# Step orders of a fused transformer kernel: four hand-merged queue orders replaced by finer ones, with named PSUM banks

## The chip, the cores and the metric

The kernel runs on the 8 cores of one Trainium2 chip. Each core works on its own four sequences, and the cores exchange nothing. The metric is the device time in microseconds of the slowest core. Engine names follow the profile: PE is TensorE (PEld its weight loads), ACT is ScalarE, DVE is VectorE, POOL is GpSimd, SP is SyncE, which issues the transfers.

## The reference

x is 32 sequences of 128 tokens with 512 features, float32; a core has 4 of them. Two blocks follow one another, and four stages can be told apart:

```
# block 0, conditioned by silu(cond); a layernorm before each stage
norm = layernorm(x) * (1 + scale) + shift             # shift, scale, gate from silu(cond) @ ada_w
x    = x + gate_msa * mask * (gelu(norm @ ssm_w1) @ ssm_w2 + gelu(norm @ bwd_w1) @ bwd_w2)   # stage SSM
x    = x + gate_mlp * (gelu_tanh(norm' @ ff_w1) @ ff_w2)                                     # stage FF
# block 1, conditioned by cond
q, k, v = norm'' @ wq, wk, wv ; 16 heads of 32
x    = x + softmax(q k^T / sqrt(32)) v @ wo                                                  # stage ATT
x    = x + gelu(norm''' @ w1) @ w2                    # w1 is 512 x 2048                       stage FFN
```

(Biases are left out here.) The reference is in float32. The kernel multiplies in a rounded format (fp32r) and splits each weight and each activation into a rounded part HI and a rest LO; a product is the sum of HI·HI, HI·LO and LO·HI.

## The kernel before

**Tiles and stages.** The four sequences are four tiles of 128 tokens; tiles 0 and 1 are half 0, tiles 2 and 3 half 1. A feed-forward stage is cut into hidden chunks of 128: chunks 0 to 7 are SSM for half 0, 8 to 15 SSM for half 1, 16 to 31 FF in the same way, 32 to 63 FFN in two turns of 8 chunks for each half. Chunk g takes one weight slot i (128 columns of the first matrix, 128 rows of the second).

**Steps.** Every engine runs a list of steps strictly in order; a step waits on semaphores for what it needs.
- `m1 g` (PE, 12 matmuls of 256 columns) fills a PSUM bank; `gelu g` (ACT) writes the rounded h and, into the same bank, the exact one; `split_h g` (DVE) writes the rest of h; `m2 g` (PE, 6 matmuls of 512 columns) adds into the PSUM tensor `wide`. h is a ring of H_RING entries, so `gelu g` also waits for `m2` of g - H_RING.
- `hi i` (ACT) rounds a staged weight slot and `lo i` (POOL) takes its rest; the staging buffer (5 units of 512 KB, filled by SP in the order of STREAM) is free again after `lo`. A weight slot is one of 10, so `hi i` waits for the last reader of slot i - 10.
- At a stage change, for each tile: `finish` (DVE) adds the stage's result to x, `stats` (DVE), `rstd` (POOL), `normalise` (ACT, writes `xhat`), `turn` (PE, four transposes into a bank), `modulate` (ACT or DVE, in place), `x_hi` and `x_lo` (DVE) write the two parts of the turned tile.
- The conditioning needs `ada` (PE, one step multiplies four staged units), `ada_rows` (DVE), `ada_turn` (PE) and `table` (DVE). The two gates go through DRAM: SP stores them after the second `ada` and spreads them over the partitions of `probs` and `probsT`, from where `finish` of SSM and FF reads them.
- Attention has `kq` 0 to 15 (8 for each half), `scores` (two steps a tile), `max`, `exp`, `invert`, `divide` (POOL) for each group of four heads, `turn_probs` (PE, one step a tile, 16 transposes), `copy_turned` (two of four on each of ACT and DVE), `v`, `weigh`, `out_hi`, `out_lo`, `proj`.

**What sets the order.** Four lists written out by hand: PE_ORDER, ACT_ORDER, DVE_ORDER and POOL_ORDER. In a feed-forward stage they are loops with insertions: PE takes `m1 g+2` and then `m2 g` (LEAD 2; LEAD_FFN 3 in FFN), ACT and DVE follow one chunk at a time. The loops end at chunk 31, and attention's part is written out.

**Banks.** Four PSUM banks serve every PE step that isn't `m2`, `scores` or `turn_probs`. They are given out round-robin in the order of PE_ORDER: a step takes bank `BANK_AT % 4` and waits until whoever took that bank four steps of that kind earlier has been read (`take_bank`, `bank_read`).

**Names the change touches.** H_RING = 3, `xhat` with 2 entries (`normalise n` waits for `turn n-2`), `first_product` (m1; HI·HI and LO·HI alternate over k, then HI·LO), `second_product` (m2), `turn_probs`, `round_x` (x_hi), `modulated`, `copy_turned`.

Of the kernel before, what the change touches and what calls it, by code (L numbers as in the profile page):

```python
# [114 lines left out]
PE_AFTER = {0: [("turn", 2)], 4: [("turn", 3), ("ada", 1)], 6: [("ada", 2)], 8: [("ada_turn", 2)], 11: [("turn", 4), ("turn", 5)],  # L115
            19: [("turn", 6)], 20: [("ada", 3), ("turn", 7)], 21: [("ada_turn", 3)], 24: [("ada", 4)], 26: [("turn", 8)],
            28: [("turn", 9)], 34: [("turn", 15)]}
PE_ORDER = [("ada_start", 0), ("ada", 0), ("turn", 0), ("ada_turn", 0), ("turn", 1), ("m1", 0), ("m1", 1)]
for _g in range(30):
    PE_ORDER += [("m1", _g + LEAD), ("m2", _g)] + PE_AFTER.get(_g, [])  # L120
PE_ORDER += [("m2", 30), ("m2", 31), ("ada_turn", 4), ("kq", 0), ("kq", 1), ("kq", 2), ("kq", 3), ("kq", 4), ("kq", 5), ("kq", 6),
             ("turn", 10), ("turn", 11), ("scores", 0), ("kq", 7), ("scores", 1), ("kq", 8), ("v", 0), ("kq", 9), ("v", 1),
             ("turn_probs", 0), ("kq", 10), ("scores", 2), ("scores", 3), ("weigh", 0), ("kq", 11), ("kq", 12), ("proj", 0),
             ("kq", 13), ("kq", 14), ("turn_probs", 1), ("kq", 15), ("scores", 4), ("scores", 5), ("weigh", 1), ("v", 2),
             ("turn", 12), ("proj", 1), ("turn_probs", 2), ("v", 3), ("turn", 13), ("weigh", 2), ("scores", 6), ("scores", 7),
             ("proj", 2), ("m1", 32), ("m1", 33), ("m1", 34), ("turn_probs", 3), ("m1", 35), ("weigh", 3), ("turn", 14), ("m2", 32),
             ("proj", 3)]
# [6 lines left out]

ACT_ORDER = [("silu", 0), ("normalise", 0), ("normalise", 1), ("hi", 0), ("modulate", 1), ("hi", 1), ("hi", 2), ("hi", 3), ("gelu", 0), ("hi", 4), ("gelu", 1),
             ("hi", 5), ("hi", 6)]
ACT_AFTER = {0: [("normalise", 2)], 1: [("normalise", 3)], 3: [("hi", 7)], 9: [("normalise", 4), ("normalise", 5)], 11: [("hi", 8), ("hi", 9)], 12: [("modulate", 5), ("hi", 10), ("hi", 11)],
# [765 lines left out]
```

## Time and profile before

| | |
|---|---|
| median of 3 runs | 321.39 us (321.15 to 321.79) |
| the profiled execution, its own time | 323.14 us |
| its span on the slowest core (core 7) | 321.6 us |
| spans of the eight cores | 315.7 to 321.6 us |
| PE busy | 277.3 us, 86% |
| PE weight loads | 239.6 us, 75% |
| ACT, DVE, POOL busy | 148.9, 128.5, 135.5 us |
| transfers | 37.94 MB, mean 118 GB/s |

PE is busy most of the span; the question for each stretch is what PE waits for when it isn't. A wait of another engine costs nothing by itself. The profile's granted clock (PEclk) says at which of its two levels PE ran: 1.00 is 2.4 GHz, 0.5 is 1.2 GHz, and a slice between them is a mixture.

### The profile page before, as it was taken

How to read it: one execution, taken by the hardware profiler on the slowest of the kernel's cores; microseconds unless marked ns; L12 is line 12 of the kernel's file. 1: busy time of each engine (PE TensorE's matmuls, PEld its weight loads, DVE VectorE, ACT ScalarE, POOL GpSimd, SP SyncE). 2: the span in 40 equal slices, each digit the busy share in tenths (PEclk: the TensorE clock that was granted, in tenths of full speed). 3: DMA queues.
4: the chain of work that ended last, by engine and by line, in shares of the span. 5: the costliest groups of instructions: out<-in, count | busy, mean ns of one | idle time of the engine just before them, and what ended most of it. 6: DMA issues, size and time to landing. Idle time of an engine off the chain costs nothing.

```text
span 321.6 us, 6014 instructions; the slowest of 8 cores (315.7 to 321.6 us)
## 1 busy us (share of the span) xinstructions
PE 277.3 (86%) x1992; PEld 239.6 (75%) x1992; DVE 128.5 (40%) x305; ACT 148.9 (46%) x358; POOL 135.5 (42%) x102
## 2 busy tenths in 40 slices
PE   1555889998999999989999984996299999999995
PEld 0254777797987878889788963885288999999994
DVE  1261414184275665574744446552414121111312
ACT  1348241218764337334679773493323266342221
POOL 0259451014856137909366961098211484520000
PEclk9999599999999999999999998699779999999999
DMA  6999626698844869602112320003120320000101
GB/s 174 326 271 235 210 66 205 218 249 174 315 155 130 204 239 277 197 4 72 61 44 89 116 84 1 1 7 137 57 65 0 132 65 3 0 0 3 65 2 65
DMA packets 11438, 37.94 MB, mean 118 GB/s; under 512 B 1408, under 2 KB 1680, under 8 KB 11152
## 3 DMA queue, kind: packets, MB, share of 16 engines
q1 hardware_dynamic: 11408, 37.55, 38.6%
q8 instruction: 17, 0.28, 0.4%
q14 instruction: 13, 0.11, 0.1%
HBM read 36.48 MB, written 1.06 MB: 117 GB/s over the span
## 4 chain that ended last, share of the span: by engine, by line
PE 61%; DVE 9%; ACT 9%; issue 8%; DMA 6%; POOL 4%; SPq 1%; DVEq 1%; ACTq 0%; POOLq 0%
PE banks L406 31%; PE wide L478 23%; DMA staging<-stream_dram 6%; ACT probs L635 4%; PE banks L439 3%; POOL weights L822 2%; PE banks L419 2%; DVE banks L673 1%; PE wide L541 1%; DVE bn L661 1%; DVE wide L753 1%; ACT banks L616 1%; ACT h L615 1%; DVE xn L686 1%; POOL rstd L816 1%
## 5 line engine op out<-in xcount | busy, mean ns | idle before, releaser
L406 PE MATMUL banks<-xn,weights 128*128 128x256 f32 x960 | 132.6, 291 | 14.5 <-DVE h L690 6.4
L406 PEld LDWEIGHTS banks<-xn,weights 128*128 128x128 f32 x960 | 126.6, 197 | 22.9 <-issue 19.0
L822 POOL TENSOR_TENSOR weights<-staging,weights 128x1024 fp32r<-128x1024 f32 x40 | 95.1, 2392 | 61.6 <-ACT weights L587 61.6
L478 PE MATMUL wide<-weights,h 128*128 128x512 f32 x384 | 100.4, 400 | 0.1
L478 PEld LDWEIGHTS wide<-weights,h 128*128 128x128 f32 x384 | 69.8, 193 | 12.2 <-issue 0.3
L615 ACT ACTIVATE h<-banks,consts 128x256 fp32r<-128x256 f32 x64 | 30.2, 472 | 84.6 <-PE wide L478 47.4
L690 DVE TENSOR_TENSOR h<-banks,h 128x256 fp32r<-128x256 f32 x64 | 27.1, 423 | 94.0 <-ACT banks L616 94.0
L587 ACT ACTIVATE weights<-staging 128x1024 fp32r<-128x1024 f32 x40 | 41.8, 1061 | 17.5 <-DMA staging<-stream_dram 12.3
L816 POOL TENSOR_TENSOR rstd<-var_eps,neg_half 128x1 f32<-128x1 f32 x16 | 8.8, 549 | 59.3 <-DVE var_eps L665 59.3
L594 ACT ACTIVATE xhat<-x_tiles,centre,rstd 128x512 f32<-128x512 f32 x16 | 13.0, 816 | 33.7 <-POOL centre L818 33.7
L616 ACT ACTIVATE banks<-banks,consts 128x256 f32<-128x256 f32 x64 | 28.3, 442 | 0.0
L841 POOL TENSOR_TENSOR probs<-probs,inv 128x512 f32<-128x512 f32 x16 | 16.6, 1040 | 27.2 <-DVE inv L789 27.2
L673 DVE TENSOR_SCALAR banks<-banks,tables 128x128 f32<-128x128 f32 x52 | 17.7, 411 | 25.5 <-PE banks L419 25.4
L635 ACT ACTIVATE probs<-wide,negmax 128x128 f32<-128x128 f32 x64 | 22.8, 411 | 3.4 <-DVE negmax L779 3.4
L439 PE MATMUL banks<-staging,silu 128*32 128x256 f32 x96 | 8.3, 466 | 10.7 <-ACT silu L580 5.9
L419 PE MATMUL banks<-consts,xhat 128*128 128x128 f32 x64 | 11.1, 304 | 6.2 <-ACT xhat L594 6.2
L635 ACT ACTIVATION_READ_ACCUMULATOR probs<-wide,negmax 128x1 f32 x64 | 16.0, 250 | 0.0
L419 PEld LDWEIGHTS banks<-consts,xhat 128*128 128x128 f32 x64 | 8.3, 156 | 9.8 <-issue 9.0
L406 PE MATMUL banks<-weights,oT 128*128 128x512 f32 x48 | 12.4, 408 | 3.1 <-DVE h L690 1.7
L439 PEld LDWEIGHTS banks<-staging,silu 128*32 128x32 f32 x96 | 2.7, 119 | 14.9 <-issue 14.1
L406 PEld LDWEIGHTS banks<-weights,oT 128*128 128x128 f32 x48 | 9.0, 195 | 5.8 <-issue 4.1
L661 DVE BATCH_NORM_STATS2 bn<-x_tiles 128x6 f32<-128x512 f32 x16 | 11.0, 689 | 4.8 <-DMA x_tiles<-x_dram 4.6
(54 smaller groups left out, 186.5 us busy)
## 6 DMA issues: line engine op xcount, KB each, us to landing
staging<-stream_dram SPq DMA_DIRECT2D x60, 512.0 KB, 5.0
x_tiles<-x_dram SPq DMA_DIRECT2D x4, 256.0 KB, 8.7
probs<-gate_rows SPq DMA_DIRECT2D x1, 1024.0 KB, 7.4
probsT<-gate_rows SPq DMA_DIRECT2D x1, 1024.0 KB, 12.6
out_dram<-x_tiles SPq DMA_DIRECT2D x4, 256.0 KB, 2.1
bias_rows<-ssm_b_dram SPq DMA_DIRECT2D x1, 256.0 KB, 6.1
bias_rows<-bwd_b_dram SPq DMA_DIRECT2D x1, 256.0 KB, 9.3
bias_rows<-ff_b_dram SPq DMA_DIRECT2D x1, 256.0 KB, 13.4
```

The source lines that it names most:

```text
L406: done = nc.tensor.matmul(target, lhs, rhs, start=first and s == 0, stop=last and s == len(steps) - 1)
L419: last = nc.tensor.transpose(target[:, k * P:(k + 1) * P], xhat[:, n % 2, k * P:(k + 1) * P], ident)
L439: last = nc.tensor.matmul(target[unit * COND_COLS:(unit + 1) * COND_COLS, 0:HALF_D], (silu if p <= ADA_FF else cond)[:, k, :], weight[:, u ...
L478: return nc.tensor.matmul(wide[:, HALF_TILES * half + tile, :], h[:, g % H_RING, a, tile * P:(tile + 1) * P], slot(i, b)[:, D:2 * D], star ...
L587: nc.scalar.activation(slot(i, HI), staged(STREAM_AT["w", i]), ACT.Copy).then_inc(hi_done, 1)
L615: nc.scalar.activation(h[:, g % H_RING, HI, :], bank("m1", g)[:, 0:HTOK], function, bias=bias).then_inc(hhi_done, 1)
L616: nc.scalar.activation(bank("m1", g)[:, HTOK:2 * HTOK], bank("m1", g)[:, 0:HTOK], function, bias=bias).then_inc(act_done, 1)
L635: last = nc.scalar.activation(probs[:, j, m, :], wide[:, j, m * P:(m + 1) * P], ACT.Exp, bias=negmax[:, j, m:m + 1], accum_out=rowsum[:, j ...
L673: last = nc.vector.tensor_scalar(part, part, tables[:, stage, 1, k, tile:tile + 1], tables[:, stage, 0, k, tile:tile + 1], ALU.mult, ALU.add)
L690: nc.vector.tensor_tensor(h[:, g % H_RING, LO, :], bank("m1", g)[:, HTOK:2 * HTOK], f32(h[:, g % H_RING, HI, :]), ALU.subtract).then_inc(h ...
L822: nc.gpsimd.tensor_tensor(slot(i, LO), staged(STREAM_AT["w", i]), f32(slot(i, HI)), ALU.subtract).then_inc(lo_done[1], 1)
L841: nc.gpsimd.tensor_tensor(probs[:, j, :, :], probs[:, j, :, :], inv[:, j, :].unsqueeze(2).to_broadcast([P, KC, P]), ALU.mult).then_inc(pro ...
```

## The change

The four orders become four strings of steps (`step:n`, for PE steps that take a bank `step:n@bank`). Steps become finer, and the orders differ almost everywhere:

- `m1` can be split into `m1_start` (HI·HI, which needs only the rounded weights and the rounded x) and the rest; within `m1` the matmuls are now ordered HI·HI, then LO·HI, then HI·LO. `m2` becomes `m2_start` (h's HI part) and `m2` (its LO part). `ada` becomes one step for each staged unit, `turn_probs` one step for each group of four heads.
- H_RING goes from 3 to 4, `xhat` from 2 to 4 entries. PE may run up to six `m1` steps between two `m2` steps.
- The bank of a step is chosen in the string, and the step waits for the last user of that bank.
- `x_hi` runs on either engine: 8 of 16 on ACT (0, 1, 2, 6, 7, 8, 12, 13). Of the `modulate` steps 10 of 16 are on ACT (before: 3), of `copy_turned`, now `copy`, 4 of 16 (before: 8).
- All `lo` steps are on POOL, as before; STREAM, the order of SP's transfers, is the same.
- Added waits: a `copy` into `probsT` waits for `weigh` of the tile before, `out_hi` for `proj` of the tile before, `ada_rows` from p = 2 on for an `ada_turn`.

```diff
-LEAD = 2
-LEAD_FFN = 3
-H_RING = 3
+H_RING = 4
+XHATS = 4
...
+PE_STEPS = """
+ada:0@0 ada:1 turn:0@1 ada:2 turn:1@2 ada:3 ada_turn:0@3 m1_start:0@0 m1:0 m1:1@3 m1:2@1 m2_start:0 m2:0 m2_start:1 m2:1 m2_start:2 m1:3@2 m1:4@0 m2:2
+m2_start:3 m2:3 ada:4@3 m2_start:4 m2:4 ada:5 m1:5@1 m1:6@2 ada:6 ada:7 ada:8@0 m1:7@1 ada:9 turn:2@3 turn:3@2 ada:10 m2_start:5 m2:5 m2_start:6 m2:6
+m1_start:8@1 m2_start:7 m1:8 m1:9@3 m1:10@2 m1:11@1 m1:12@3 m1:13@2 m2:7 m2_start:8 ada:11 m2:8 m2_start:9 m2:9 m2_start:10 m2:10 m2_start:11 m1:14@0
+m1:15@1 ada_turn:2@3 m2:11 turn:4@2 m2_start:12 turn:5@0 m2:12 m2_start:13 m2:13 m2_start:14 m2:14 m1_start:16@3 m1:16 m1:17@1 m1:18@2 m1:19@0
...
+m2:26 m2_start:27 m2:27 m2_start:28 m2:28 m2_start:29 m2:29 m2_start:30 m2:30 kq:0@3 m2_start:31 m2:31 kq:1@1 kq:2@0 kq:3@2 kq:4@3 kq:5@1 kq:6@0
+kq:7@2 scores:0 turn:10@3 scores:1 turn:11@1 v:0@0 v:1@2 turn_probs:0 kq:8@3 kq:9@1 turn_probs:1 kq:10@0 turn_probs:2 turn_probs:3 kq:11@2 scores:2
+scores:3 kq:12@3 kq:13@1 weigh:0@0 kq:14@2 turn_probs:4 turn_probs:5 turn_probs:6 kq:15@3 turn_probs:7 proj:0@0 scores:4 weigh:1@1 scores:5 v:2@2
+proj:1@3 turn_probs:8 v:3@0 turn_probs:9 turn_probs:10 turn:12@1 turn_probs:11 turn:13@2 weigh:2@3 scores:6 scores:7 m1_start:32@0 m1:32 m1:33@1
+m1:34@2 proj:2@3 turn_probs:12 turn_probs:13 m1:35@3 turn_probs:14 turn_probs:15 m1:36@0 m2_start:32 weigh:3@1 turn:14@2 m2:32 m1:37@3 proj:3@1
+m1:38@0 m1:39@2 m2_start:33 m2:33 m2_start:34 turn:15@1 m2:34 m2_start:35 m2:35 m2_start:36 m2:36 m1_start:40@3 m1:40 m1:41@0 m1:42@1 m1:43@2 m1:44@3
...
+ACT_STEPS = """
+silu:0 normalise:0 normalise:1 hi:0 modulate:0 hi:1 x_hi:0 x_hi:1 hi:2 hi:3 gelu:0 hi:4 gelu:1 gelu:2 hi:5 hi:6 gelu:3 hi:7 gelu:4 normalise:2 gelu:5
+normalise:3 gelu:6 gelu:7 modulate:2 x_hi:2 gelu:8 gelu:9 gelu:10 hi:8 gelu:11 hi:9 gelu:12 gelu:13 gelu:14 normalise:4 normalise:5 gelu:15 modulate:5
...
+gelu:30 gelu:31 hi:22 hi:23 hi:24 kq:0 hi:25 kq:1 kq:2 kq:3 kq:4 normalise:10 kq:5 normalise:11 kq:6 kq:7 modulate:10 exp:0 exp:1 exp:2 exp:3 kq:8
+kq:9 kq:10 copy:2 hi:26 kq:11 hi:27 exp:4 exp:5 exp:6 exp:7 out_hi:0 kq:12 copy:6 kq:13 kq:14 hi:28 hi:29 kq:15 out_hi:1 exp:8 exp:9 exp:10 exp:11
+normalise:12 hi:30 normalise:13 hi:31 copy:11 x_hi:12 x_hi:13 out_hi:2 exp:12 exp:13 exp:14 exp:15 gelu:32 copy:14 gelu:33 gelu:34 gelu:35
+normalise:14 out_hi:3 modulate:14 gelu:36 hi:32 hi:33 normalise:15 gelu:37 modulate:15 gelu:38 gelu:39 gelu:40 gelu:41 gelu:42 gelu:43 gelu:44 hi:34
...
+DVE_STEPS = """
+bq:0 stats:0 stats:1 ada_rows:0 table:0 modulate:1 stats:2 stats:3 x_lo:0 x_lo:1 split_h:0 split_h:1 split_h:2 split_h:3 split_h:4 split_h:5
+ada_rows:1 split_h:6 split_h:7 modulate:3 x_hi:3 x_lo:2 x_lo:3 split_h:8 split_h:9 split_h:10 finish:0 finish:1 ada_rows:2 split_h:11 stats:4 stats:5
...
+invert:8 values:2 invert:9 finish:9 copy:8 invert:10 stats:13 invert:11 values:3 copy:9 copy:10 modulate:12 modulate:13 x_lo:12 x_lo:13 max:12 max:13
...
+POOL_STEPS = """
+neg_half:0 rstd:0 rstd:1 lo:0 lo:1 lo:2 lo:3 lo:4 lo:5 lo:6 lo:7 rstd:2 rstd:3 add_b2:0 lo:8 lo:9 rstd:4 rstd:5 lo:10 lo:11 lo:12 lo:13 lo:14 lo:15
+rstd:6 rstd:7 lo:16 lo:17 rstd:8 rstd:9 bias:8 bias:9 lo:18 lo:19 lo:20 lo:21 lo:22 lo:23 lo:24 rstd:10 rstd:11 lo:25 bias:10 bias:11 divide:0
+divide:1 divide:2 divide:3 lo:26 lo:27 divide:4 divide:5 divide:6 divide:7 lo:28 lo:29 rstd:12 divide:8 divide:9 divide:10 rstd:13 divide:11 lo:30
+bias:12 bias:13 lo:31 divide:12 divide:13 divide:14 divide:15 rstd:14 bias:14 rstd:15 lo:32 lo:33 bias:15 lo:34 lo:35 lo:36 lo:37 lo:38 lo:39
...
+TAKERS = list(BANK_OF)
+USER_BEFORE = {step: [s for s in TAKERS[:n] if BANK_OF[s] == BANK_OF[step]][-1:] for n, step in enumerate(TAKERS)}
...
-            def first_product(g):
+            def first_start(g):
+
                 stage, half, c, i = chunk(g)
                 target = take_bank("m1", g)
                 if is_first_chunk(g):
...
+                products(target[:, 0:HTOK], [(slot(i, HI)[:, k * P:(k + 1) * P], tokens(half, HI, k)) for k in range(KC)], first=True)
...
+                products(target, [(slot(i, LO)[:, k * P:(k + 1) * P], tokens(half, HI, k)) for k in range(KC)])
                 if is_first_chunk(g):
                     pe.wait_ge(xn_ready, BPC * stage + HALF_TILES * (half + 1))
...
+                products(target, [(slot(i, HI)[:, k * P:(k + 1) * P], tokens(half, LO, k)) for k in range(KC)], last=True).then_inc(m1_done, 1)
```

## Rows read from the trace of the kernel before

**Rows 1.** Windows: us, PE, PEld, DVE, ACT, POOL busy, PEclk, DMA share, GB/s.
```profile
34.00:60.00 26.00, 24.74 (x185) 20.18 (x184) 9.63 (x25) 6.66 (x14) 7.24 (x6) 0.91 0.48 151
60.00:87.50 27.50, 26.25 (x169) 23.42 (x169) 13.20 (x32) 14.59 (x27) 10.50 (x8) 1.00 0.89 247
87.50:137.80 50.30, 48.97 (x348) 41.52 (x347) 30.46 (x74) 24.11 (x45) 27.74 (x20) 1.00 0.65 198
137.80:231.50 93.70, 75.94 (x686) 66.50 (x684) 49.09 (x113) 56.98 (x186) 49.70 (x42) 0.95 0.18 57
...
137.80:166.30 28.50, 26.84 (x215) 24.38 (x213) 17.42 (x43) 15.89 (x49) 15.07 (x13) 1.00 0.13 38
...
239.90:312.20 72.30, 72.18 (x465) 65.43 (x463) 15.01 (x35) 28.66 (x60) 21.60 (x10) 1.00 0.09 30
```

**Rows 2.** Timeline of PE, 20 to 44 us: start, duration, what, idle before.
```profile
20.92 4.93 PE L406 MATMUL banks<-xn,weights 128*128 128x256 f32 x24 [3.56 <-DVE xn L680]
...
33.48 1.09 PE L419 MATMUL banks<-consts,xhat 128*128 128x128 f32 x4 [3.77 <-ACT xhat L594]
34.22 2.91 PE L406 MATMUL banks<-xn,weights 128*128 128x256 f32 x12
36.93 2.38 PE L478 MATMUL wide<-weights,h 128*128 128x512 f32 x6
39.15 1.59 PE L406 MATMUL banks<-xn,weights 128*128 128x256 f32 x12
40.57 1.55 PE L478 MATMUL wide<-weights,h 128*128 128x512 f32 x6
41.96 1.59 PE L406 MATMUL banks<-xn,weights 128*128 128x256 f32 x12
```

**Rows 3.** Timeline of PE, 201 to 237 us.
```profile
201.27 1.94 PE L560 MATMUL banks<-probsT,values 128*32 128x128 f32 x32 [4.70 <-DVE xn L686]
203.14 2.09 PE L541 MATMUL wide<-keys_queries 32*128 32x128 f32 x32
...
216.81 1.08 PE L560 MATMUL banks<-probsT,values 128*32 128x128 f32 x32 [0.77 <-ACT probsT L642]
...
222.68 2.99 PE L406 MATMUL banks<-weights,oT 128*128 128x512 f32 x12 [1.70 <-DVE h L690]
231.46 2.90 PE L406 MATMUL banks<-xn,weights 128*128 128x256 f32 x12 [5.78 <-DVE h L690]
234.15 2.72 PE L478 MATMUL wide<-weights,h 128*128 128x512 f32 x6
```

**Rows 4.** Groups of instructions: busy, mean ns, idle before.
```profile
L822 POOL TENSOR_TENSOR weights<-staging,weights 128x1024 fp32r<-128x1024 f32 x40 | 95.1, 2392 | 61.6 <-ACT weights L587 61.6
L642 ACT ACTIVATE probsT<-wide 128x512 f32<-128x512 f32 x8 | 4.5, 600 | 2.2 <-PE wide L548 2.2
```

**Rows 5.** Timeline of all engines: a modulate on DVE and ACT, lo 2, hi 5, two inverts.
```profile
17.11 1.37 DVE L673 TENSOR_SCALAR banks<-banks,tables 128x128 f32<-128x128 f32 x4
17.52 1.48 ACT L603 ACTIVATE banks<-banks,tables 128x128 f32<-128x128 f32 x4 [1.21 <-PE banks L419]
...
24.13 2.38 POOL L822 TENSOR_TENSOR weights<-staging,weights 128x1024 fp32r<-128x1024 f32 x1 [1.66 <-ACT weights L587]
...
30.85 1.06 ACT L587 ACTIVATE weights<-staging 128x1024 fp32r<-128x1024 f32 x1 [0.79 <-DMA staging<-stream_dram]
...
161.42 0.18 DVE L789 RECIPROCAL inv<-rowsum 128x4 f32<-128x4 f32 x1 [0.60 <-ACT probs L635]
...
162.82 0.18 DVE L789 RECIPROCAL inv<-rowsum 128x4 f32<-128x4 f32 x1 [1.22 <-ACT probs L635]
```

**Rows 6.** The stream's transfers, from issue to landing, min, median, max.
```profile
DMA to landing us min/median/max: 3.3/5.0/20.4
```

**Rows 7.** Timeline of all engines: finish 11, after proj 3, and normalise 15.
```profile
225.85 0.69 DVE L768 TENSOR_TENSOR x_tiles<-banks,x_tiles 128x512 f32<-128x512 f32 x1 [3.42 <-PE banks L406]
...
229.16 0.81 ACT L594 ACTIVATE xhat<-x_tiles,centre,rstd 128x512 f32<-128x512 f32 x1 [8.19 <-POOL centre L818]
```

More of the change, by code:

```diff
@@ L109, in y_order @@
     return 2 * (2 if stage == FFN else stage) + half
[L115 to L127, printed above, removed]
@@ L128 @@
-for _g in range(33, CHUNKS):
-    PE_ORDER += ([("m1", _g + LEAD_FFN)] if _g + LEAD_FFN < CHUNKS else []) + [("m2", _g)] + PE_AFTER.get(_g, [])
-BANKS = 4
[L134 to L142, printed above, removed]
@@ new lines @@
+gelu:60 gelu:61 gelu:62 gelu:63
+"""
+DVE_STEPS = """
+bq:0 stats:0 stats:1 ada_rows:0 table:0 modulate:1 stats:2 stats:3 x_lo:0 x_lo:1 split_h:0 split_h:1 split_h:2 split_h:3 split_h:4 split_h:5
+ada_rows:1 split_h:6 split_h:7 modulate:3 x_hi:3 x_lo:2 x_lo:3 split_h:8 split_h:9 split_h:10 finish:0 finish:1 ada_rows:2 split_h:11 stats:4 stats:5
+split_h:12 split_h:13 split_h:14 table:2 modulate:4 split_h:15 x_hi:4 x_lo:4 x_hi:5 x_lo:5 split_h:16 split_h:17 finish:2 finish:3 stats:6 split_h:18
+split_h:19 stats:7 split_h:20 split_h:21 split_h:22 ada_rows:3 table:3 x_lo:6 split_h:23 ada_rows:4 table:4 x_lo:7 finish:4 finish:5 stats:8
@@ new lines @@
+split_h:24 split_h:25 stats:9 split_h:26 split_h:27 x_lo:8 split_h:28 split_h:29 x_hi:9 x_lo:9 split_h:30 split_h:31 finish:6 finish:7 stats:10
+stats:11 max:0 modulate:11 x_hi:10 x_hi:11 max:1 max:2 invert:0 max:3 x_lo:10 x_lo:11 invert:1 values:0 values:1 copy:0 invert:2 invert:3 copy:1
+copy:3 max:4 max:5 max:6 max:7 invert:4 invert:5 invert:6 copy:4 copy:5 invert:7 out_lo:0 copy:7 finish:8 stats:12 max:8 out_lo:1 max:9 max:10 max:11
+invert:8 values:2 invert:9 finish:9 copy:8 invert:10 stats:13 invert:11 values:3 copy:9 copy:10 modulate:12 modulate:13 x_lo:12 x_lo:13 max:12 max:13
@@ new lines, with steps @@
+"""
+def steps(text):
+    order, bank_of = [], {}
+    for word in text.split():
+        word, _, bank = word.partition("@")
+        step, _, n = word.partition(":")
+        order.append((step, int(n)))
+        if bank:
+            bank_of[step.removesuffix("_start"), int(n)] = int(bank)
+    return order, bank_of
+PE_ORDER, BANK_OF = steps(PE_STEPS)
+ACT_ORDER, DVE_ORDER, POOL_ORDER = (steps(text)[0] for text in (ACT_STEPS, DVE_STEPS, POOL_STEPS))
+BANKS = 4
+TAKERS = list(BANK_OF)
+USER_BEFORE = {step: [s for s in TAKERS[:n] if BANK_OF[s] == BANK_OF[step]][-1:] for n, step in enumerate(TAKERS)}
@@ L208, in cond_seq_kernel, with shared @@
+def shared(step, n):
+    return tuple(sum(s == step and i <= n for s, i in order) for order in (DVE_ORDER, ACT_ORDER))
 def cond_seq_kernel(nc, t, out):
@@ L396, in take_bank @@
             def take_bank(step, n):
-                at = BANK_AT[step, n]
-                if at >= BANKS:
-                    pe.wait_ge(*bank_read(*BANK_ORDER[at - BANKS]))
-                return banks[:, at % BANKS, :]
+                for before in USER_BEFORE[step, n]:
+                    pe.wait_ge(*bank_read(*before))
+                return bank(step, n)
             def products(target, steps, first=False, last=False):
@@ L799, in out_low @@
                                         f32(oT[:, HI, :, :].rearrange("p k t -> p (k t)")), ALU.subtract).then_inc(out_ready, 1)
[L801 removed]
+            work = {"bq": scale_bq, "stats": stats, "modulate": modulate, "x_hi": round_x, "x_lo": rest_of_x, "split_h": split_h, "ada_rows": take_rows,
                     "table": table, "finish": finish, "values": add_value_bias, "max": row_max, "invert": invert,
[L803 removed]
+                    "copy": copy_turned, "out_lo": out_low}
             for step, n in DVE_ORDER:
```

212 lines of the change are left out of this document (88 added, 124 removed), and 3 rows, old and new, of the table ACT_AFTER.

## The prediction

> **What bounds the kernel now.** I read the clock and span of the cores first (core 7 is the slowest; no die stands out), then PE's busy time by stretches, then PE's own timeline at each place where it stops, and last the engine that it stopped for.
>
> PE is busy 86% of the span, and which share of the rest can be had differs by stretch [rows 1]. Between 239.9 and 312.2 us it is busy 72.18 of 72.30 at full clock: nothing can be won there. Starts of 39.15, 40.57 and 41.96 give one chunk's price: an m1 takes 1.42 us and an m2 1.39 [rows 2]. Elsewhere PE stands still: 1.26 us in 34 to 60 (and 3.77 just ahead of it [rows 2]), 1.25 and 1.33 in 60 to 137.8, and 17.76 in 137.8 to 231.5, attention and its two borders [rows 1]. Of these 17.76, three waits hold 12.18: 4.70, 1.70 and 5.78 [rows 3]. What is ahead of 33 us (conditioning, first tiles, transfers) and the tail after the last m2 have an unchanged chain.
>
> The clock adds to it. After the waits of 3.56, 3.77, 4.70 and 5.78 PE ran at the lower of its levels (1.2 GHz), seen in durations: an m1 took 2.91 and 2.90 instead of 1.59, an m2 2.38 and 2.72 instead of 1.55, a weigh 1.94 instead of 1.08 [rows 2, 3]. After shorter waits it did not fall: 137.8 to 166.3 has 1.66 us of them and stays at 1.00 [rows 1].
>
> So the bound is PE in order, and what it loses is heads of its queue that wait for a result while later steps are ready. The new orders change just that; the same matmuls run, of the same shape.
>
> **A: SSM's first half.** The order before has turn 2 right after m2 0, and PE stood 3.77 us for its xhat, then 1.26 for an x_lo (the idle share of 34 to 60 [rows 1]). The new order puts turns 2 and 3 behind m1 7. What is late next is POOL's lo at 2.39 us each [rows 4], now back to back. lo 2 ends at 26.5, as in its row [rows 5], whose start is set by the landing of its unit; then lo 3 at 28.9, lo 4 at 31.3, lo 5 at 34.3 (its hi ends at 31.9 after a wait for its unit [rows 5]), lo 6 at 36.7, lo 7 at 39.1. PE, walked step by step at the prices above, comes to m1 3 at 31.3, m1 4 at 32.7, m1 5 at 37.6 and m1 6 at 39.0, each after its lo. At some 41.4 it comes to ada:8, whose unit goes into the buffer that lo 7 frees at 39.1 and takes 3.3 to 5.0 us to land [rows 6]: a new wait of 1.0 to 2.7, I take 1.7. Gone are 3.77 + 1.26, and the low clock behind them: 1.32 (m1) + 0.83 (m2). 5.03 + 2.15 - 1.7 = **5.5 us**. Ends: 7.2 without the new wait; 2.5 if the new wait grows to a gap of 3.7 with a low clock behind it (1.0 more).
>
> m1_start 0 needs both rounded tiles, of which ACT now does both, behind hi 1: about 21.0 where the row has 20.92 [rows 2]. Between 0 and 1 us later, but lo 2 at 26.5 holds PE anyway: nothing. So too for x_lo 0 and 1, now behind stats 2 and 3.
>
> **B: 60 to 137.8.** 2.58 us of waits [rows 1]. At such a change two `finish`, `stats`, `rstd` and `normalise` run in a chain: 4.1 us from attention's one-instruction finish to the end of normalise [rows 7], 5 more finish instructions of 0.69 each by its first row, and some 1.2 for what DVE has between them: 8.8. The new order puts between m2 7 and turn 4: 3 whole m2, a start of one, 2 m1, and the rests of two m2, 8.9 us by the prices above, with an ada step and an ada_turn on top. That covers the chain barely. Between 2.6 gained and 2 lost; I take **1.0**, as the walk shows no wait and chains this close will show some.
>
> **C: attention and its borders.** 17.76 of waits. Low clock: m1 1.31, m2 1.17, weigh 0.86, and the scores behind it about the same 0.86: 4.2. Together 21.96. The new order, walked from kq 0 with 1.42 a kq, 1.40 an exp (inverts at 161.42 and 162.82 [rows 5]), 2.39 a lo:
> - 5.78 us: gelu 35 stood on ACT behind normalise 15, which needs proj 3, its finish, stats and rstd (225.85 to 229.97 [rows 7]), and m1 36 needed its bank. Now gelu 35 and 36 come ahead of normalise 15, and PE has m1 38, m1 39, m2 33 and a start behind proj 3, 5.2 us, before it needs turn 15. Gone.
> - 4.70: weigh 2 had to take a bank that turn 13 held until x_lo 13. Now it takes bank 3 from proj 1, read long before. Gone; in its place weigh 2 waits for copy 11, which ACT reaches behind hi 30, normalise 13 and hi 31 (hi 30 waits for v 3): 1.2 us.
> - exp 4 now stands behind hi 26, which waits for kq 11, and divide 4 behind lo 26 and 27 on POOL (4.8 us). turn_probs 5 and 6 come on PE a little before their divides: 2.7 us.
> - The small waits before were 17.76 - 12.18 = 5.6. The walk shows none of them, but it has no semaphore latency, so I keep half: 2.8.
> 21.96 - 1.2 - 2.7 - 2.8 = **15.3**. Ends: 21.9 with none left; 7.2 if each of the four tiles' divides leaves what tile 1's do (4 x 2.7 instead of 2.7).
>
> **The engines that get more.** ACT gets 7 more modulates (1.48 each [rows 5]) and 8 roundings, and loses 4 copies. A rounding on ACT has no row; the nearest is the copy of the same size out of PSUM, 600 ns [rows 4] (ends: 370, a quarter of the modulate above, and 810, a normalise of the same size [rows 7]: 2 us either way, off PE's path). 10.4 + 4.8 - 2.4 = 12.8 us more, on an engine busy 57 of 93.7 us in its fullest stretch [rows 1]. It lies beside PE, hidden by the m1 that run ahead (up to 6, 8.5 us); without that cover each modulate ahead of a gelu costs its 1.48. The waits added (copy for weigh, out_hi for proj, ada_rows for ada_turn) are for steps that PE's order has long passed: 0, and never a gain; if weigh were late, its tile's copies and all exps behind them on ACT would wait with it. HI·LO's new place in m1 keeps 12 matmuls: 0. SP's order is unchanged; SP now passes the store of the gates at about 43, as the second group of ada steps is earlier, so finish 0 won't wait for them.
>
> **Sum.** 5.5 + 1.0 + 15.3 = 21.8. Against the profiled execution's 323.14 (span 321.6 and 1.5 around it) this gives 301.3; the median of the runs is 1.75 lower, **299.6 us**. Everything gone would be 7.2 + 2.6 + 21.96 = 31.7, or 289.7.
>
> **The clock, by row and by rule.** In the rows only waits from 3.56 us up had a slow stretch behind them, and my new waits are below 2.8, so I charge nothing. The Trainium skill, "TensorE: Matmul & The Clock Gate", section "A second HAM failure mode: psum-queue depth-cycling", tells of a kernel that cycled through PSUM banks and in which many short idles were enough to swing the clock. By that rule this change, which cuts attention's waits into more and shorter ones, would not get its clock back. The row of 137.8 to 166.3 speaks against it here. By row C is 15.3, by rule it loses the clock's 4.2 and pays more: rival 3.
>
> **Rivals.**
> 1. *The walk is right to the step*: small waits vanish too. 299.6 - 2.8 - 1.6 and some of A's 1.7 gives 294. For it: every head in the new order was free in the walk except the four named. Against: the slack at many is below 1 us. Chance 0.20.
> 2. *Attention is bound by exp, divide and turn_probs.* ACT's 16 exps take 22.4 us, with kq, hi and the new modulates between them, and POOL has lo 30, two biases and lo 31 (7.4 us) ahead of divide 12. C falls to 7.2: 299.6 + 8.1 = 307.7. For: ACT is busy 57 and POOL 50 of a stretch that shrinks from 94 to 78. Against: PE has m1 32 to 36 to fill with. Chance 0.18.
> 3. *Short waits pull the clock down.* A fall costs about 2.2 us (weigh 0.86, scores 0.86, part of proj). If it comes at each of 6 steps of attention: 13 on top, 313. Against: 1.00 in 137.8 to 166.3. Chance 0.03.
> 4. *Slower than before: POOL's lo ahead of rstd.* rstd 2, 6, 10 and the divides stand behind runs of 5, 6, 7 and 2 + 2 lo. If lo comes at the pace of landings (one unit per 5.0 us [rows 6] instead of 2.39), each run takes 2.6 us more per lo: 22 x 2.6 = 57, of which PE's lead hides some 5 for each of 5 runs: 32 lost against the 21.8 won, 332. It decides from a unit every 4.5 us on (22 x 2.13 - 25 = 21.8). Against: five buffers are in flight, and 34 to 60 us shows a DMA share of 0.48 [rows 1]. Chance 0.03.
>
> **Chances.** Main case, 296 to 303 for itself: 0.54. Rivals 0.20, 0.18, 0.03, 0.03; no change 0.02. What can be told from no change is 0.2%. Faster 0.95, same 0.01, slower 0.04. The range for 8 in 10 takes half of rival 1 and most of rival 2 (0.54 + 0.10 + 0.15): 293 to 309.
>
> **What would show it.** In the changed kernel's trace PE should idle under 2 us between 26 and 40 us; have one wait of 1 to 3 us on a DMA in an ada step; no granted clock below 0.9 after 30 us; waits of turn_probs for POOL of 2 to 3 us around kq 15 and one on ACT's copy at weigh 2; PE idle after m2 6 and up to the last m2 of 9 to 14 us in all; ACT busy about 162 us, DVE about 116. The prediction is wrong if a single wait above 3 us is left in attention, if rstd or divide stands behind a lo whose unit hasn't landed, or if gelu waits for m2 while banks are full.

## The result, and the profile after

The changed kernel takes **297.32 us** (median of four runs, 296.98 to 297.64) beside 321.27 us for the kernel before in the same comparison (320.53 to 321.79): a ratio of 0.9256, 95% interval 0.9234 to 0.9278. It is 23.95 us faster; 299.6 had been predicted. In some executions of every kernel here the cores of one die run at a lower clock and take some per cent longer; times and rows of this text are from the other executions, or from the other die.

The profiled execution took 296.98 us, its span is 295.4 us on core 0 (all cores 292.5 to 295.4). The page of it, first the busy times, then the row of the clock and the engines of the chain that ended last:

```profile
PE 271.2 (92%) x1992; PEld 233.7 (79%) x1992; DVE 115.4 (39%) x273; ACT 161.1 (55%) x390; POOL 135.5 (46%) x102
...
PEclk9999999999999999999999999999999999999999
...
PE 82%; DMA 6%; ACT 4%; issue 3%; POOL 2%; DVE 1%; SPq 1%; DVEq 0%; ACTq 0%; POOLq 0%
```

The reader is to see that PE runs the same number of matmuls, is busy for 92% of the span instead of 86%, and that no slice of the clock's row is below nine tenths. The span fell by 321.6 - 295.4 = 26.2 us. PE's idle time fell from 44.3 to 24.2 (20.1), and its busy time from 277.3 to 271.2 (6.1, the same matmuls at a higher clock). The profiled execution before was 1.9 us above its median and this one 0.3 below, which is the difference between 26.2 and 23.95.

PE's waits of the changed kernel, grouped by the waiting line (us in total, times, longest):

```profile
PE banks L414 <- DMA staging<-stream_dram: 10.4, 4, 6.0
PE banks L389 <- ACT xn L594: 4.3, 1, 4.3
...
PE wide L532 <- POOL probs L833: 1.8, 5, 0.4
PE banks L402 <- ACT xhat L578: 1.1, 1, 1.1
```

The first two belong to the start, which has its counterpart before the change, but for 1.69 us of the first (ada:8, below). The 4.70, 1.70 and 5.78 us of [rows 3] and the 3.77 us of [rows 2] are gone; what attention has left for POOL's divide is 1.8 us in five pieces. The windows, cut where the stages meet, which answers to [rows 1] (columns as there):

```profile
34.00:53.10 19.10, 17.41 (x140) 12.65 (x139) 5.53 (x14) 8.43 (x18) 7.01 (x7) 1.00 0.77 229
...
77.50:132.50 55.00, 53.77 (x385) 45.94 (x385) 24.42 (x62) 36.73 (x70) 33.63 (x22) 1.00 0.53 179
132.50:212.50 80.00, 77.32 (x715) 68.16 (x714) 47.27 (x103) 56.72 (x189) 50.50 (x42) 1.00 0.23 77
```

Attention and its borders took 93.7 us with 17.76 idle at a clock of 0.95 before; now it is 80.0 us with 2.68 idle at 1.00. The idle times can be compared, the lengths can't: the second window holds 715 matmuls and the first 686, since other steps now stand at the borders. The last wait of the start and the two largest behind it, in PE's timeline (start, duration, what, idle before):

```profile
21.77 7.27 PE L389 MATMUL banks<-xn,weights 128*128 128x256 f32 x36 [4.25 <-ACT xn L594]
...
45.88 0.64 PE L414 MATMUL banks<-staging,silu 128*32 128x256 f32 x8 [1.69 <-DMA staging<-stream_dram]
...
100.19 0.41 PE L424 MATMUL banks<-consts,ada_rows 128*128 128x128 f32 x2 [1.13 <-DVE ada_rows L698]
```

The second row is the new wait of ada:8 for its unit, which the prediction priced at 1.7. On the eight cores PE's waits for such units between 30 and 47 us add up to 0.6 to 1.8 us.

### The profile page after: what moved, and what is told of

Its sections match the earlier page's. It is cut to its first block, busy times and chain, and to the rows that moved or that the text cites. A ratio compares the mean times of both kernels' runs of the same rounds, so it can differ in the third digit from the quotient of the medians.

```text
span 295.4 us, 6091 instructions; the slowest of 8 cores (292.5 to 295.4 us)
## 1 busy us (share of the span) xinstructions
PE 271.2 (92%) x1992; PEld 233.7 (79%) x1992; DVE 115.4 (39%) x273; ACT 161.1 (55%) x390; POOL 135.5 (46%) x102
## 4 chain that ended last, share of the span: by engine, by line
PE 82%; DMA 6%; ACT 4%; issue 3%; POOL 2%; DVE 1%; SPq 1%; DVEq 0%; ACTq 0%; POOLq 0%
PE banks L389 44%; PE wide L451 29%; DMA staging<-stream_dram 6%; PE banks L414 3%; PE banks L402 2%; POOL probs L833 1%; PE wide L532 1%; PE wide L524 1%; PE banks L543 1%; ACT probs L624 1%; ACT weights L571 1%; POOL weights L814 1%; ACT xhat L578 1%; PE banks L424 1%; ACT banks L587 0%
## 5 line engine op out<-in xcount | busy, mean ns | idle before, releaser
L389 PE MATMUL banks<-xn,weights 128*128 128x256 f32 x960 | 124.5, 288 | 4.5 <-ACT xn L594 4.3
L389 PEld LDWEIGHTS banks<-xn,weights 128*128 128x128 f32 x960 | 121.5, 195 | 8.2 <-issue 6.1
L451 PE MATMUL wide<-weights,h 128*128 128x512 f32 x384 | 94.7, 395 | 0.0
L571 ACT ACTIVATE weights<-staging 128x1024 fp32r<-128x1024 f32 x40 | 41.4, 1063 | 19.3 <-DMA staging<-stream_dram 9.4
L414 PE MATMUL banks<-staging,silu 128*32 128x256 f32 x96 | 9.2, 470 | 10.4 <-DMA staging<-stream_dram 10.4
L587 ACT ACTIVATE banks<-banks,tables 128x128 f32<-128x128 f32 x40 | 14.8, 430 | 5.4 <-PE banks L402 3.8
L624 ACT ACTIVATION_READ_ACCUMULATOR probs<-wide,negmax 128x1 f32 x64 | 15.4, 240 | 0.0
L769 DVE TENSOR_REDUCE negmax<-wide 128x4 f32<-128x512 f32 x16 | 10.2, 679 | 7.5 <-PE wide L524 7.5
L679 DVE TENSOR_TENSOR xn<-banks,xn 128x512 fp32r<-128x512 f32 x16 | 10.7, 685 | 5.0 <-ACT xn L594 4.4
L389 PE MATMUL banks<-weights,xn 128*128 128x512 f32 x48 | 11.8, 398 | 0.0
L389 PE MATMUL banks<-weights,oT 128*128 128x512 f32 x48 | 11.7, 394 | 0.0
```

Source lines behind the costliest of these rows:

```text
L389: done = nc.tensor.matmul(target, lhs, rhs, start=first and s == 0, stop=last and s == len(steps) - 1)
L414: last = nc.tensor.matmul(target[unit * COND_COLS:(unit + 1) * COND_COLS, 0:HALF_D], (silu if p <= ADA_FF else cond)[:, k, :], weight[:, u ...
L451: return nc.tensor.matmul(wide[:, HALF_TILES * half + tile, :], h[:, g % H_RING, a, tile * P:(tile + 1) * P], slot(i, b)[:, D:2 * D], star ...
L571: nc.scalar.activation(slot(i, HI), staged(STREAM_AT["w", i]), ACT.Copy).then_inc(hi_done, 1)
L587: last = nc.scalar.activation(part, part, ACT.Identity, bias=tables[:, stage, 0, k, tile:tile + 1], scale=tables[:, stage, 1, k, tile:tile ...
L624: last = nc.scalar.activation(probs[:, j, m, :], wide[:, j, m * P:(m + 1) * P], ACT.Exp, bias=negmax[:, j, m:m + 1], accum_out=rowsum[:, j ...
```

## The experiments

The theory at the start: the gain is in the step orders alone, since each large wait was a head of PE's queue waiting for a result while later steps were ready.

### The orders, or the rings and the banks

Four kernels with the changed code. Two have the orders before, written out as strings with their round-robin banks:

```diff
-H_RING = 4        # e1 only; e2 keeps 4 and 4
-XHATS = 4
+H_RING = 3
+XHATS = 2
...
-ada:0@0 ada:1 turn:0@1 ada:2 turn:1@2 ada:3 ada_turn:0@3 m1_start:0@0 m1:0 m1:1@3 m1:2@1 ...
+ada:0@0 ada:1 ada:2 ada:3 turn:0@1 ada_turn:0@2 turn:1@3 m1_start:0@0 m1:0 m1:1@1 m1:2@2 m2_start:0 m2:0 turn:2@3 ...
```

> The changed program, but its four step lists are those of the kernel before, with its round-robin banks, its share of engines, 3 entries for h and 2 for xhat. What stays of the change: m1's matmuls as HI-HI, LO-HI, HI-LO, the added waits, signals per finer step. Theory (all of the gain is in the orders): 321.3 us within 1. Rival (m1's new matmul order or the finer signals gain by themselves): 2 us or more below 321.

> As e1, but with 4 entries for h and for xhat, the orders still those of the kernel before. Theory (an engine that takes its steps in a fixed order can't use room that the order doesn't reach for): within 1 us of e1, as no wait above 0.2 us of PE in the trace before was for an entry of h or xhat. Rival (the buffers give the slack): 3 to 8 us faster than e1.

The first took 321.3 to 321.8 us in three executions and 323.2 in a fourth (ratio to the kernel before 1.0015, 0.9957 to 1.0073); the second 319.8 to 322.0, median 320.65 (0.9940, 0.9894 to 0.9986). The waits of the second kernel are those before:

```profile
PE banks L389 <- DVE h L683: 8.3, 4, 5.8
PE banks L402 <- ACT xhat L578: 6.0, 4, 3.6
...
PE banks L543 <- DVE xn L679: 4.7, 1, 4.7
```

So without the orders the split m1, the order of products inside it, the finer steps' code and four entries instead of three and two bring 1.4 us by the medians, 3.4 at the far end of the interval, and 0.7 by the mean span of a core (317.4 for 318.1).

Two more take one half of the orders each, cut at kq 0 on every engine: the new orders up to there and those before behind it, and the other way round.

```diff
 # e3: PE, from kq 0 on (ACT, DVE, POOL likewise)
-kq:0@3 m2_start:31 m2:31 kq:1@1 kq:2@0 kq:3@2 ...
+m2_start:31 m2:31 kq:0@3 kq:1@0 kq:2@1 kq:3@2 ...
 # e4: PE, up to kq 0
-ada:0@0 ada:1 turn:0@1 ada:2 turn:1@2 ada:3 ...
+ada:0@0 ada:1 ada:2 ada:3 turn:0@1 ada_turn:0@2 turn:1@3 ...
```

> New orders up to the end of FF (chunk 31 and what belongs to it), those of the kernel before from attention on; 4 entries for h and xhat. Theory (the two parts of the gain are independent, and the early one is SSM's first half and the small waits up to attention): 6 to 7 us of the gain, so about 315; PE idles less than 2 us between the first m1 and the end of the first 8 chunks, and the waits of 4.7 and 5.8 us in attention are still there with a low clock behind them. Rival (an early gain is given back where the weights or the conditioning come late for attention): above 318.

> The reverse: the orders of the kernel before up to the end of FF, new ones from attention on. Theory: 17 to 18 us of the gain of 24, so about 304, and e3's and e4's gains add up to the whole within 1 us. Rival (attention's new order only works because the early part runs ahead): above 308, with a sum of gains below 20.

New early alone: 316.5 and 317.4 us, 0.9841 (0.9793 to 0.9888), or 5.1 us of the 322.1 that the kernel before took beside it. New late alone: 301.3 to 301.5 us, 0.9359 (0.9335 to 0.9382), or 20.6 us. About 315 and 304 had been expected, so the early half was put too high and the late one too low. The two sum to 8.0% where the whole change has 7.4%, within the intervals' width. By the mean span of a core (318.1 before, 313.0 and 298.0 with one half, 293.6 with both) the halves bring some 25 us and the whole 24.5. Their waits say the same. Of new early:

```profile
PE banks L389 <- DVE h L683: 7.7, 3, 5.8
PE banks L543 <- DVE xn L679: 4.7, 1, 4.7
```

Of new late, where these two are gone and the early ones are back:

```profile
PE banks L402 <- ACT xhat L578: 4.2, 2, 3.5
...
PE wide L532 <- POOL probs L833: 2.1, 5, 0.8
```

The orders carry the gain, four fifths of it in attention.

### One step of ACT and the 5.78 us

The prediction put the 5.78 us of [rows 3] down to a gelu behind normalise 15. This kernel moves one gelu (and its split_h) back behind it:

```diff
-normalise:14 out_hi:3 modulate:14 gelu:36 hi:32 hi:33 normalise:15 gelu:37 ...
+normalise:14 out_hi:3 modulate:14 hi:32 hi:33 normalise:15 gelu:36 gelu:37 ...
-out_lo:3 x_hi:14 split_h:36 x_lo:14 finish:11 stats:15 split_h:37 ...
+out_lo:3 x_hi:14 x_lo:14 finish:11 stats:15 split_h:36 split_h:37 ...
```

> The changed kernel with one step moved: gelu 36 on ACT behind normalise 15, and split_h 36 on DVE behind stats 15. That puts back one head of a queue like the one that cost 5.78 us before. PE comes to m1 38 at the end of proj 3 and has to wait for finish, stats, rstd, normalise, gelu and split_h: 4.1 us from finish to normalise, and 1.3 behind it. Theory (one such head costs its chain, and the clock's fall behind it): a wait of 5 to 5.5 us, a granted clock below 0.8 in the 6 us behind it, 6 to 7.5 us slower than 297.3. Rival (PE has slack elsewhere that takes it up): less than 4 us slower.

It took 305.8 to 306.1 us in three executions (309.2 in a fourth; 0.9544, 0.9436 to 0.9652), 8 to 9 us more than the changed kernel. PE's timeline on the slowest core, at the end of proj 3 and after it:

```profile
208.96 2.91 PE L389 MATMUL banks<-weights,oT 128*128 128x512 f32 x12
217.66 5.46 PE L389 MATMUL banks<-xn,weights 128*128 128x256 f32 x24 [5.79 <-DVE h L683]
```

The wait is back to the hundredth (5.79 for 5.78), and with it the slow clock: 24 matmuls in 5.46 us, where 24 take 3.04 elsewhere. The windows of the same core:

```profile
212.00:219.00 7.00, 1.34 (x6) 1.37 (x7) 2.15 (x5) 3.49 (x5) 4.60 (x4) 0.84 0.08 11
219.00:226.00 7.00, 7.00 (x35) 6.47 (x34) 0.22 (x1) 0.81 (x2) 2.08 (x2) 0.67 0.40 140
```

One wait of 5.79 us costs 8 to 9, more than the 6 to 7.5 expected: a third of its price is the clock.

### Chosen banks or position alone

The prediction held that the places of the steps do the work. This kernel keeps every order and gives PE's steps from kq 0 up to the start of chunk 40 their banks round-robin:

```diff
-m1:34@2 proj:2@3 turn_probs:12 turn_probs:13 m1:35@3 turn_probs:14 turn_probs:15 m1:36@0 m2_start:32 weigh:3@1 turn:14@2 ...
+m1:34@2 proj:2@3 turn_probs:12 turn_probs:13 m1:35@0 turn_probs:14 turn_probs:15 m1:36@1 m2_start:32 weigh:3@2 turn:14@3 ...
```

> The changed kernel, with banks given out round-robin in PE's order from kq 0 to m1_start 40, the chosen ones elsewhere. Theory (what removed the 4.7 us wait is where the steps stand, as by round-robin too weigh 2 would get the bank of proj 1): 0 to 1.5 us slower than 297.3. Rival (the chosen bank is what does it): 4 us slower or more, with a single wait above 2 us at a step that takes a bank in attention.

It took 306.4, 309.0 and 309.8 us (0.9612, 0.9487 to 0.9738), and the mean span of a core is 303.3 us where the changed kernel has 293.4; the theory expected 1.5 us more at most and fell. m1 35 now wants the bank of m1 32, whose gelu stands on ACT behind tile 3's exps. PE on core 5, turn_probs 12 and 13, then m1 35:

```profile
194.42 1.03 PE L532 MATMUL wide<-consts,probs 128*128 128x128 f32 x8
198.48 2.90 PE L389 MATMUL banks<-xn,weights 128*128 128x256 f32 x12 [3.03 <-DVE h L683]
```

In the changed kernel m1 35 takes bank 3 from proj 2, and waits 0.25 us for the finish that reads it. On the same core further waits of 1.79, 1.25 and 0.78 us follow in the next steps. weigh 2 is not among them: it waits 0.64 us for its copy, as in the changed kernel. So in attention the orders and the banks are one choice: with other banks this same order gives back about 10 of its 20 us.

### Half of x's roundings on ScalarE

The first kernel has all 16 x_hi on DVE again, each just ahead of its x_lo; the second leaves only those of blocks 0 and 1 on ACT.

```diff
-silu:0 normalise:0 normalise:1 hi:0 modulate:0 hi:1 x_hi:0 x_hi:1 hi:2 ...   # ACT
+silu:0 normalise:0 normalise:1 hi:0 modulate:0 hi:1 hi:2 ...                 # e5 only
...
-finish:11 ... modulate:12 modulate:13 x_lo:12 x_lo:13 ...                    # DVE
+finish:11 ... modulate:12 modulate:13 x_hi:12 x_lo:12 x_hi:13 x_lo:13 ...    # both; likewise 2, 6, 7, 8
```

> The changed kernel, with all 16 roundings of x on DVE again, the 8 moved ones right ahead of their x_lo (x_hi 2 ahead of x_hi 3). Theory (PE is the bound, and both engines have room): within 1 us of the changed kernel's 297.3; it may even be faster at the start, where ACT's hi 1 stands ahead of two roundings. Rival (half of the roundings on ACT is what lets the chains at stage changes end in time): 2 to 5 us slower, with new waits of m1_start or kq for DVE's rounding.

> The changed kernel with x_hi on VectorE from block 2 on, and blocks 0 and 1 on ScalarE as changed. Theory (of the move of half of the roundings to ScalarE only the first two matter, since there VectorE is still at the statistics; later either engine has time): within 0.5 us of the changed kernel, 296.8 to 297.9 us. Rival (VectorE is late in the stretch of 20 to 53 us and in attention when it has these 0.687 us operations too): 299 to 300 us, as with all of x_hi on VectorE, with waits of TensorE for VectorE's xn.

Their medians are 299.98 us (0.9342, 0.9292 to 0.9391) and 299.15 us (0.9289, 0.9228 to 0.9350), beside the changed kernel's 297.3 to 297.8; the first was expected within 1 us of it. The mean span of a core says it more sharply: 293.4 us for the changed kernel in three executions, 297.1 with all x_hi on DVE, 295.3 with two left on ACT. Two waits make up the 3.7 us. PE on core 0 of the first kernel:

```profile
24.52 6.47 PE L389 MATMUL banks<-xn,weights 128*128 128x256 f32 x36 [6.59 <-DVE xn L673]
...
192.94 4.55 PE L389 MATMUL banks<-xn,weights 128*128 128x256 f32 x36 [1.39 <-DVE xn L673]
```

The first is the start: 6.59 us instead of 4.26, the same on all eight cores, since DVE comes to x_hi 0 only after stats 3. The second is m1_start 32, which needs x_hi 13 from a DVE that has just done the modulates of both tiles; it is 1.32 to 1.39 us on all eight cores, and nothing in the changed kernel. 2.33 + 1.35 = 3.7. The second kernel has only the latter, and 0.24 to 0.38 us at m1_start 24 for x_hi 7:

```profile
189.15 4.54 PE L389 MATMUL banks<-xn,weights 128*128 128x256 f32 x36 [1.38 <-DVE xn L673]
```

The theory that only the start matters missed by that wait (299.15 where 296.8 to 297.9 was expected). By these waits, of the eight moved roundings 0 and 1 together are worth 2.3 us, 12 and 13 together 1.4 and 6 and 7 some 0.3; the mean spans share the 3.7 as 1.8 for 0 and 1 and 1.9 for the others.

### Two entries for xhat

```diff
-XHATS = 4
+XHATS = 2
```

> The changed kernel with 2 entries for xhat instead of 4. Theory (the order alone makes the gain, the entries only let a normalise be issued early): within 0.5 us of the changed kernel, 296.8 to 297.9 us. Rival (ScalarE's normalises are issued so early in the new order that with 2 entries they wait for the modulates, and the exps and gelus queued behind them come late): 299 to 303 us, with waits of TensorE for ScalarE's results in attention of 1 us or more.

296.4 to 298.6 us, median 297.5 (0.9239, 0.9195 to 0.9282); the mean span of a core is 293.4, to the tenth that of the changed kernel, whose second series was this:

> The changed kernel itself, once more, beside the others on the same chip: 297.0 to 297.7 us. If it stands more than 0.5 us away, the differences under 1 us between runs on different chips are not to be read.

297.0 to 297.9 us (0.9237, 0.9202 to 0.9272). The two further entries of xhat bring nothing in these orders. With h it is otherwise: three entries can't be had under them. m1 13 takes the bank of m1 10, and with three entries gelu 10 would wait for m2 7, which stands behind m1 13 on PE, so neither would ever run. The fourth entry gains nothing by itself, but the orders need it.

### Short waits and the clock

Rival 3 said that short waits pull the clock down. This kernel lets POOL do one more operation, on a scratch tensor, ahead of divide 4:

```diff
-divide:1 divide:2 divide:3 lo:26 lo:27 divide:4 ...
+divide:1 divide:2 divide:3 lo:26 lo:27 delay:0 divide:4 ...
+            def delay(n):
+                pool.wait_ge(rows_loaded, 16 * (len(ROW_VECTORS) - 2))
+                nc.gpsimd.tensor_tensor(scratch[:, :, :], rows[:, 2:4, :], rows[:, 2:4, :], ALU.add)
```

> The changed kernel with one more instruction on POOL ahead of divide 4 (a sum of 1024 columns into a tile that nobody reads). It makes POOL late by 2.4 us where turn_probs 4 already waits 0.4. Theory: PE's wait at turn_probs 4 becomes 2.8 us, the run gets 2.4 us slower (1.5 to 2.8), and the granted clock stays at 1.00 behind that wait, as behind the waits of up to 1.7 us seen so far. Rival 1 (short waits pull the clock down): a clock below 0.95 in the 10 us behind it and over 3.5 us slower. Rival 2 (POOL isn't on the path here): under 0.5 us.

There is one time to compare, 297.7 us, 0.4 above the changed kernel's median, which one execution can't tell from nothing. The mean span of a core in it is 295.4 us, and no execution of the changed kernel has more than 294.1, so the delay does seem to reach the end; that rests on one execution. The rows say more. turn_probs 4 now waits 2.24 us for POOL instead of 0.39. Core 2:

```profile
167.66 0.63 PE L533 MATMUL wide<-consts,probs 128*128 128x128 f32 x4 [2.24 <-POOL probs L834]
168.66 0.63 PE L533 MATMUL wide<-consts,probs 128*128 128x128 f32 x4 [0.37 <-POOL probs L834]
169.66 0.63 PE L533 MATMUL wide<-consts,probs 128*128 128x128 f32 x4 [0.37 <-POOL probs L834]
```

Core 3 of the same execution, the same steps and then kq 15:

```profile
165.41 0.63 PE L533 MATMUL wide<-consts,probs 128*128 128x128 f32 x4 [2.23 <-POOL probs L834]
166.41 2.08 PE L533 MATMUL wide<-consts,probs 128*128 128x128 f32 x8 [0.37 <-POOL probs L834]
168.14 2.31 PE L390 MATMUL banks<-xn,weights 128*128 128x256 f32 x12
```

The same wait, and on core 3 eight matmuls take 2.08 us (elsewhere 1.04), with a granted clock of 0.77 in 164 to 168 us and 0.74 in the 3 us behind; core 2 shows 1.00 in both. So a wait of 2.2 us can bring the clock down and need not. A clock of 1.00 had been expected behind it.

### Five more moves

One kernel moves one or two steps at each wait that the changed kernel still has:

```diff
-turn:0@1 ada:2 turn:1@2 ada:3 ada_turn:0@3     +turn:0@1 ada:2 ada:3 turn:1@2 ada_turn:0@3
-ada:7 ada:8@0 m1:7@1 ada:9                     +ada:7 m1:7@1 ada:8@0 ada:9
-m2_start:19 ada_turn:3@0 m2:19 m2_start:20     +m2_start:19 m2:19 m2_start:20 ada_turn:3@0
-turn_probs:4 turn_probs:5 turn_probs:6 kq:15@3 +turn_probs:4 kq:15@3 turn_probs:5 turn_probs:6
-modulate:0 hi:1 x_hi:0 x_hi:1   (ACT)          +modulate:0 x_hi:0 hi:1 ; DVE: modulate:1 x_hi:1
```

> The changed kernel with five moves, one for each wait that its trace still shows: turn 1 goes behind the step ada 3; m1 7 goes ahead of ada 8 (so that the transfer ada 8 waits for has another 4 us); ada_turn 3 goes behind m2_start 20; kq 15 goes behind turn_probs 4; x_hi 0 and x_hi 1 are issued right after their own modulates. Theory (what is left of TensorE's idle time in the changed kernel is each time an order of two or three steps, and a wait that is moved away comes back nowhere): the start gains 1.0 to 1.5 us, ada 8's 1.7 us wait nearly all goes, the 1.1 us in ada_turn 3 goes, of the 1.8 us for POOL's probs some 0.7 goes: 293.5 to 295 us beside the changed kernel's 297.3. Rival (the waits are set by the amount of work of the engine behind them, so that each comes back at the next step): 296.5 to 297.5, with as much idle time of TensorE as in the changed kernel. Rival 2 (ada 8's transfer is limited by the ring and the DMA queues and its wait only moves to a later ada step): 295 to 296, with a DMA wait of over 1 us in another ada step.

It is slower than the changed kernel beside it: 300.7 to 303.9 us, median 301.6 (0.9373, 0.9317 to 0.9430), against 297.0 to 297.9. What was read off for the early moves did come. On core 0 the first m1 starts at 19.25 us, where the changed kernel's second series has 22.32; it then waits 1.32 us for x_lo 1, so that only 1.0 us of this reaches m2. The wait in ada_turn 3 is gone, that of ada:8 on this core too, and at weigh 0 it is 2.5 us ahead (159.17 against 161.68). On core 6 one ada step still waited 3.77 us for its unit and another 1.67. What went wrong is the move of kq 15. PE, core 0, from turn_probs 4 to proj 0:

```profile
162.27 0.63 PE L532 MATMUL wide<-consts,probs 128*128 128x128 f32 x4 [0.39 <-POOL probs L833]
164.12 1.67 PE L389 MATMUL banks<-xn,weights 128*128 128x256 f32 x12 [1.22 <-ACT keys_queries L617]
165.63 1.04 PE L532 MATMUL wide<-consts,probs 128*128 128x128 f32 x8
168.51 0.63 PE L532 MATMUL wide<-consts,probs 128*128 128x128 f32 x4 [1.84 <-POOL probs L833]
169.11 4.58 PE L389 MATMUL banks<-weights,oT 128*128 128x512 f32 x12
```

kq 15 wants the bank of kq 12, which ACT reads only after tile 1's 16 exps: 1.22 us. All behind kq 15 is later too, and one of them is turn_probs 5, for whose copy DVE waits with invert 7 queued behind it. DVE, core 0:

```profile
166.41 0.69 DVE L786 COPY probsT<-wide 128x512 f32<-128x512 f32 x1 [2.64 <-PE wide L532]
167.01 0.17 DVE L779 RECIPROCAL inv<-rowsum 128x4 f32<-128x4 f32 x1
```

invert 7 depends on nothing of turn_probs 5, but stands behind it; POOL's divide 7 waits for invert 7, and turn_probs 7 for the divide: 1.84 us. Then proj 0 takes 4.58 us instead of 3.01, at the lower clock. 3.45 us of waits instead of 1.12 and 1.57 of clock make 3.9; at weigh 1 the 2.5 us lead has become a lag of 1.4 (174.27 against 172.88). The rival that each wait comes back at the next step holds for this one move and not for the early ones. A kernel with the other four moves alone was not run; whether it beats 297.3 is open.

## Why the prediction was right, and where it was not

**Bound and mechanism** were right. PE in order is the bound, the gain comes from its queue's heads, and the profile after has the shape foreseen: no wait above 2.5 us outside the start, on core 0 none at all between 26 and 40 and one DMA wait in ada:8 (1.69 for 1.7), ACT 161.1 us for about 162, DVE 115.4 for about 116. A rounding on ACT, a cost without a row before, is this one:

```profile
L594 ACT ACTIVATE xn<-banks 128x512 fp32r<-128x512 f32 x8 | 4.7, 601 | 1.2 <-DVE banks L666 0.7
```

**C was too small**: 15.3 predicted, 19.3 by the profiles (21.96 less the 2.68 left), 20.6 by the kernel with only the late orders. The step that failed is what would be left over. turn_probs 4 to 6 left 1.13 us, not 2.7; weigh 2 left 0.64 for its copy, not 1.2; and of the small waits 0.9 remained, not the 2.8 that were kept as half of what there was, on no row's evidence. The walk from row to row had shown none of them and was nearer. Rival 1 was right in attention.

**A was too large**: 5.5 predicted; 4.8 by the rows of the two slowest cores, and about 3.8 by the runs. The waits went as foreseen, 5.03 to 1.69. But "between 0 and 1 us later, but lo 2 at 26.5 holds PE anyway: nothing" was wrong. Before, PE did stand for lo 2; here are m1 2 and m2 0 on core 7 before, and m2 0 on core 0 after:

```profile
26.66 1.66 PE L406 MATMUL banks<-xn,weights 128*128 128x256 f32 x12 [0.81 <-POOL weights L822]
28.16 1.55 PE L478 MATMUL wide<-weights,h 128*128 128x512 f32 x6
...
28.87 3.82 PE L451 MATMUL wide<-weights,h 128*128 128x512 f32 x16
```

Now the first m1 starts 0.85 us later (21.77 for 20.92), twelve more matmuls run slowly, that wait is gone, and m2 0 comes 0.71 us later: 3.34 + 2.15 - 0.71 = 4.8. The kernel with only the early orders gained 5.1 us, of which B has 1.35, so 3.8 is left for A. The prediction read A off core 7 alone, where turn 2 waited 3.77 us; on the eight cores of that execution it waited 1.99 to 4.01. That x_hi 0 and 1 belong to the path at the start is shown by the kernel with x_hi on DVE. That edit, which the prediction did not price, kept this term from being some 2 us smaller.

**B** was 1.35 for 1.0. Late and early together, 4.0 more in C, 1.7 less in A and 0.35 more in B, are 2.7; 299.6 less 297.3 is 2.3. That the total missed by less than its largest term did is luck: the errors of C and A have opposite signs.

**Two statements on weigh 2 were wrong.** The bank was held by turn 12 with x_lo 12, not by turn 13. And it is not the chosen bank that frees weigh 2: round-robin in the new order gives it proj 1's bank as well, and the wait stays away. The chosen banks matter one step later, at m1 35, which the prediction did not see; it nowhere priced the banks, worth about 10 us here.

**PE idle between m2 6 and the last m2**, forecast as 9 to 14 us, is 3.9 (1.23 and 2.68 in the windows).

**The clock.** It came back entirely after 30 us, on all eight cores, so the sum by rows held and rival 3 did not. But its ground, that only waits from 3.56 us up had a slow stretch behind them, is refuted as a bound: 3.03, 2.23 and 1.24 us were followed by one on some cores. The trace of the kernel before could have told it. The prediction read core 7 alone; on core 2 turn 2 waited 2.42 us, and an m1 and an m2 behind it took 2.26 and 2.54 us instead of 1.59 and 1.55:

```profile
31.09 0.63 PE L419 MATMUL banks<-consts,xhat 128*128 128x128 f32 x4 [2.42 <-ACT xhat L594]
31.47 2.26 PE L406 MATMUL banks<-xn,weights 128*128 128x256 f32 x12
33.53 2.54 PE L478 MATMUL wide<-weights,h 128*128 128x512 f32 x6
```

The Trainium skill, "TensorE: Matmul & The Clock Gate", section "A second HAM failure mode: psum-queue depth-cycling", says that frequent small idles between groups can make the clock swing. By that rule the clock should have swung in the changed kernel's attention, whose waits are all short; its windows show 1.00 with 2.68 us of them. In the kernel with five moves it did fall behind 0.39 + 1.22 us of waits on three cores, so there the rule and the trace agree.

## What to carry to other kernels

Where the tensor engine is bound by the order of its queue, take each large wait from its timeline, find what the awaited result stands behind on its own engine, and move that; a walk with one price per step from rows was good to 4 us in its largest term. Read more than one core before a rule is taken from a trace. A step that takes a buffer or bank carries that buffer's last reader with it, so an order and the assignment of its banks must be looked at together, and before a step is moved in one queue, follow who waits for the steps that it is put ahead of, over two or three queues. Roundings or copies that two engines can do belong to the one that is free at that moment; here only those at the start and at two borders mattered.
